# Single tiles of edges, later loads and another order at three turns of a four-layer graph network kernel

## The chip, the cores and the metric

One core of a Trainium2 chip runs the whole kernel in one launch. Its engines are TensorE (matmuls, PE in the rows), VectorE (DVE), ScalarE (ACT), GpSimd (POOL) and SyncE (SP, which here only issues DMAs); 16 DMA engines serve the core. The metric is the device time of one execution in microseconds, as the median over runs. Lower is better.

## What is computed

A graph of 1250 nodes with 1024 features and 20000 edges (sorted by target) goes through four layers, each with a residual. In every layer h = relu(layernorm(x)).

```python
W = jnp.zeros((1024, 1024)).at[src, dst].add(edge_weight)      # only indices below 1024
x = x + h @ W.T + bias                                          # layer 0
x = x + sage(relu(sage(h)))                                     # layer 1, two SAGE steps
x = x + relu(segment_sum((h @ Wg)[src] * norm, dst) + b)        # layer 2, GCN
# layer 3, relational: one weight per edge type, then a gate
u = h @ root + bias
for r in range(8):
    mask = (edge_type == r)
    mean = segment_sum(h[src] * mask[:, None], dst) / max(count_r, 1)
    u = u + mean @ weight[r]
z = concat([u, h]) @ w_gate + b_gate
x = x + tanh(u) * z + h * (1 - z)
```

## The kernel before

**Products.** The nodes lie in TILES = 10 tiles of 128 rows (the last has 98). Every product is made in float32r with both operands split into a high and a low part, so one product over a chunk k of 128 features is three matmuls (hi x hi, hi x lo, lo x hi) of 512 columns. The work is a list of BLOCKS: a weight matrix and one half of its 512 columns. A group is one tile of one block, 24 matmuls; a group has PARTS = 4 places of six matmuls. Places number the work of all engines: TensorE, VectorE, ScalarE and SyncE each run through the same places in their own program, and tables such as EDGE_AT, TAKE_AT, NORM_AT and weight_prep say what an engine does at a place. Nothing is scheduled by a tool: the order in the code is the order on each engine, and semaphores tie the engines together. Groups write the banks 3, 4 and 5 in turn.

**Turning.** Before each layer the rows h are transposed on TensorE (turn, in three chunks of tiles), copied by ScalarE (turn_hi) and subtracted by VectorE (turn_lo) to give hT_hi and hT_lo. Three turn banks (0 to 2) are in turn, so the fourth transpose waits for the first turn_lo. Weights are split in the same way (split_wide_hi on ScalarE, split_wide_lo on VectorE, line 1564) from raw, a ring of 12 slots that SyncE fills.

**Layer 0.** Its matrix is scattered together in DRAM by GpSimd, so its product runs in four PASSES over the features, as they come; the last pass is chunk 7 alone, three matmuls for each of the 20 half tiles, and VectorE adds each into acc (take_edge, line 1610). Then follow per tile the statistics (take_moments), the scale and shift (take_norm) and ScalarE's relu (h_tile), which the first transposes of layer 1 wait for. idle() runs products into an unused bank.

**Sums over neighbours.** In the SAGE steps and the GCN the sum over neighbours is a product with a matrix of counts, which GpSimd scatters in two tables in DRAM. For each tile d of targets SyncE loads one block of each (counts_raw and land), VectorE adds them, and TensorE multiplies by it (sum_counts, 40 matmuls per d). In the first such sums SyncE also loads ten pieces of x1 into y_raw, for the block self1.

**Layer 3.** The relations' products h @ weight[r] are stored to ytab. Edges are sorted by target tile into tiles of 128 edges, so that one tile of edges has targets in one tile of nodes; to save additions they are laid out in PAIRS of tiles. In two passes (one per half of the columns) GpSimd gathers 128 message rows per tile (msg), ScalarE and VectorE scale and split them (split_msg_hi, split_msg_lo, line 1715) and make a one-hot matrix, TensorE sums them (sum_edges, two matmuls a tile, four into one bank for a pair), and VectorE adds the bank into acc at an address that it loads from to_r (add_edges, line 1698). The first pass lies beside the relations' groups, the second beside root and gate_x: 147 places. In the first part of the second pass VectorE also adds the root product (add_root, line 1706). Before all that, acc is set to the bias by ten loads (acc_init, line 798). Then u is turned, multiplied (gate_u) and combined by GpSimd and VectorE (final).

Of the kernel before, what the change touches and what calls it, by code (L numbers as in the profile page):

```python
# [11 lines left out]
P = 128  # L12
# [50 lines left out]
LAST_IN = [6, 7, 0, 1, 2, 7, 6, 5, 4, 3, 7, 6, 5, 4]  # L63
# [21 lines left out]

TAKEN_BEFORE, LAST_USE = {}, {}
# [16 lines left out]

PAIRS = (EDGES + TILES * (2 * P - 1)) // (2 * P)
EDGE_TILES = 2 * PAIRS
# [46 lines left out]
for _p in range(PLACES):  # L152
    for _i in EDGE_AT[_p - 1]:
        if _i % 2:
            ADD_NO["edge", _i // 2] = len(ADD_NO) + 1
    if ROOT <= TAKE_AT.get(_p, 0) < GATE_X:
        ADD_NO["root", TAKE_AT[_p]] = len(ADD_NO) + 1
assert len(ADD_NO) == 2 * PAIRS + GATE_X - ROOT
# [71 lines left out]


# [4 lines left out]


def weights_at(group):
    return [j for part in range(PARTS) for j in weight_prep(PARTS * group + part)]
# [7 lines left out]
def build(nc, x, src, dst, etype, eweight, b0, self0, neigh0, b10, self1, neigh1, b11, gcn, b2, rel,  # L247
# [10 lines left out]
    to_tab = nc.dram_tensor("to_tab", (1, PAIRS), I32, kind="Internal").ap()  # L258
# [12 lines left out]
    with ctx:  # L271
# [114 lines left out]
        to_f = prep("to_f", [P, PAIRS], FP32)  # L386
        to_i = prep("to_i", [P, PAIRS], I32)
        base_of = prep("base_of", [P, TILES], FP32)
        row_count = prep("row_count", [P, TILES], BF16)
        pairs_of = prep("pairs_of", [P, TILES], FP32)  # L390
        count_i = prep("count_i", [P, TILES], I32)
        first_pair = [prep(f"first_pair{i}", [P, TILES], FP32) for i in range(2)]
        hot_tile_at = at[0]
        started = prep("started", [P, PAIRS, TILES], FP32)
# [37 lines left out]
        to_r = prep("to_r", [1, PAIRS], I32)  # L432
# [4 lines left out]
        assert idx_end <= top[0]  # L437
# [9 lines left out]
        tile_to = prep("tile_to", [P, PAIRS], I32)  # L447
        tile_to_f = prep("tile_to_f", [P, PAIRS], FP32)
# [185 lines left out]
        def _(sp):  # L634
# [80 lines left out]
            def sums(a):  # L715
# [44 lines left out]
            for group in range(EDGE_GROUPS, GATE_U + 1):  # L760
# [23 lines left out]
                if group == REL:  # L784
# [6 lines left out]
                    sp.dma_start(tile_to[:, :], to_tab.to_broadcast((P, PAIRS))).then_inc(code_in, 16)  # L791
# [116 lines left out]
        def _(act):  # L908
# [204 lines left out]
        def _(pe):  # L1113
# [762 lines left out]
```

## Time and profile before

| | us |
|---|---|
| median of 3 runs (2572.87 to 2573.92) | 2573.33 |
| the profiled execution | 2575.24 |
| span of its trace | 2573.5 |
| TensorE busy | 2502.0 (97%) |
| VectorE busy | 1229.0 (48%) |
| ScalarE busy | 861.9 (33%) |
| GpSimd busy | 1350.3 (52%) |

A busy time counts an engine's own instructions. TensorE's row says little of its pace, since matmuls overlap: one of 512 columns lasts 0.39 us in a row and the next starts 0.23 us later at full clock. The stretches named here, in us from the span's start: layer 0 to 302, the first layer's neighbour sums 542 to 639, relations from 1235, second pass of edges 2154 to 2438, gate_u from 2445.

### The profile page before, as it was taken

The page shows a single profiled execution, that of the slowest core. Times are in us where ns is not written, and L with a number is a line of the kernel's source. Part 1 is how long each engine was busy: PE and PEld are TensorE (multiplying, and loading weights), DVE is VectorE, ACT ScalarE, POOL GpSimd, SP SyncE. Part 2 cuts the span into 40 slices and gives each one's busy share as a digit, 9 for nine tenths or more (in the row PEclk, how much of TensorE's full clock was granted, in tenths as well). Part 3 has the DMA queues.
Part 4 walks back from the last instruction along what each step waited for, and adds up shares of the span by engine and source line. Part 5 has one row for each costly group of instructions (what it writes and reads, how often), then busy time and mean ns, then how long its engine had stood idle before and what let it go on. Part 6 is the DMA issues. An engine that isn't in the chain of part 4 may idle for free.

```text
span 2573.5 us, 32332 instructions
## 1 busy us (share of the span) xinstructions
PE 2502.0 (97%) x11778; PEld 1981.4 (77%) x11778; DVE 1229.0 (48%) x2254; ACT 861.9 (33%) x1724; POOL 1350.3 (52%) x1078
## 2 busy tenths in 40 slices
PE   7779999999999999999999999999999999999999
PEld 3348687887888878888788888888888887888877
DVE  7785867233341452374010100345444455777676
ACT  4551320211212123213121111333333335788742
POOL 6888888888777200000777400344344444666467
PEclk9889999999999999999999999999999999999999
DMA  6654532455322351372432222455555555667644
GB/s 217 174 124 58 130 33 34 65 128 128 53 54 64 105 177 47 114 247 83 143 110 85 81 77 81 151 165 164 163 163 164 166 161 160 192 205 225 174 151 138
DMA packets 186527, 331.77 MB, mean 129 GB/s; under 512 B 73080, under 2 KB 73960, under 8 KB 186374
## 3 DMA queue, kind: packets, MB, share of 16 engines
q1 hardware_dynamic: 102038, 236.92, 27.6%
q0 software_dynamic: 84160, 92.80, 18.2%
q8 instruction: 91, 1.49, 0.3%
q14 instruction: 62, 0.51, 0.1%
q10 hardware_dynamic: 176, 0.06, 0.0%
HBM read 241.10 MB, written 88.56 MB: 128 GB/s over the span
## 4 chain that ended last, share of the span: by engine, by line
PE 86%; POOL 7%; issue 3%; DVE 2%; DMA 2%; ACT 0%; SPq 0%; DVEq 0%; POOLq 0%
PE bank L1115 86%; POOL wtab L856 7%; DMA raw<-in_L_gnn_weight 0%; DVE acc L1610 0%; DMA wtab<-wsum,idx 0%; DMA land<-atab 0%; DVE partial L1538 0%; DVE wide L1564 0%; DVE hT_lo L1555 0%; DMA ytab<-stage 0%; DMA msg<-ytab,row_r 0%; ACT hT_hi L961 0%; DMA raw<-wtab 0%; DVE same L1437 0%; ACT wide L969 0%
## 5 line engine op out<-in xcount | busy, mean ns | idle before, releaser
L1115 PE MATMUL bank<-wide,hT_hi 128*128 128x512 f32 (+1 forms) x5440 | 1696.9, 393 | 11.0 <-DVE wide L1564 8.7
L1115 PEld LDWEIGHTS bank<-wide,hT_hi 128*128 128x128 f32 (+1 forms) x5440 | 999.0, 186 | 243.1 <-issue 6.0
L1115 PE MATMUL bank<-wide,hT_lo 128*128 128x512 f32 (+1 forms) x2720 | 1063.2, 391 | 0.0
L891 POOL DMA_INDIRECT msg<-ytab,row_r x352 | 390.4, 1109 | 587.7 <-DVE split L1715 338.3
L1115 PEld LDWEIGHTS bank<-wide,hT_lo 128*128 128x128 f32 (+1 forms) x2720 | 504.4, 185 | 117.7
L1564 DVE TENSOR_TENSOR wide<-raw,wide 128x512 fp32r<-128x512 f32 x272 | 186.5, 705 | 495.8 <-ACT wide L969 495.4
L981 ACT ACTIVATE stage<-bank 128x512 f32<-128x512 f32 (+1 forms) x180 | 107.4, 597 | 664.8 <-PE bank L1115 656.2
L856 POOL DMA_INDIRECT atab<-cnt_a,idx x157 | 267.8, 1706 | 47.9 <-issue 46.9
L1715 DVE SCALAR_TENSOR_TENSOR split<-msg,inv_r,split 128x512 fp32r<-128x512 f32 x352 | 261.4, 749 | 41.6 <-ACT one_hot L1033 33.0
L1698 DVE TENSOR_TENSOR acc<-bank,acc 128x512 f32 x176 | 121.6, 691 | 292.3 <-PE bank L1115 290.2
L856 POOL DMA_INDIRECT wtab<-wsum,idx x132 | 217.1, 1645 | 54.2 <-issue 39.0
L969 ACT ACTIVATE wide<-raw 128x512 fp32r<-128x512 f32 x272 | 163.8, 623 | 232.2 <-DMA raw<-in_L_gnn_W_neigh 101.2
L880 POOL DMA_INDIRECT inv_r<-inv_tab,inv_at x176 | 173.5, 986 | 95.8 <-issue 56.2
L1115 PE MATMUL bank<-split,one_hot 128*128 128x512 f32 x704 | 217.6, 396 | 0.8 <-DVE split L1715 0.8
L870 POOL DMA_INDIRECT edge_tab<-edge_code,edge_pos x157 | 161.9, 1031 | 50.5 <-issue 50.5
L875 POOL IOTA iota_ri<- 128x128 int32 x1 | 0.2, 230 | 326.4 <-DVE acc L1644 326.4
L1115 PEld LDWEIGHTS bank<-split,one_hot 128*128 128x128 f32 x704 | 132.0, 188 | 31.1 <-DVE split L1715 1.2
L1115 PE MATMUL bank<-hT_lo,counts 128*128 128x512 f32 (+1 forms) x600 | 144.4, 395 | 3.0 <-DVE counts L1622 3.0
L1115 PE MATMUL bank<-hT_hi,counts 128*128 128x512 f32 (+1 forms) x600 | 142.7, 392 | 0.0
L1115 PEld LDWEIGHTS bank<-hT_lo,counts 128*128 128x128 f32 (+1 forms) x600 | 112.2, 187 | 30.9 <-issue 4.2
L1115 PEld LDWEIGHTS bank<-hT_hi,counts 128*128 128x128 f32 (+1 forms) x600 | 111.2, 185 | 26.5
L1555 DVE TENSOR_TENSOR hT_lo<-bank,hT_hi 128x512 fp32r<-128x512 f32 (+2 forms) x144 | 81.3, 588 | 105.2 <-ACT hT_hi L961 104.9
(202 smaller groups left out, 1861.5 us busy)
## 6 DMA issues: line engine op xcount, KB each, us to landing
ytab<-stage SPq DMA_DIRECT2D x144, 256.0 KB, 2.5
raw<-in_L_gnn_weight SPq DMA_DIRECT2D x128, 256.0 KB, 5.2
counts_raw<-atab SPq DMA_DIRECT2D x30, 640.0 KB, 4.2
land<-atab SPq DMA_DIRECT2D x30, 640.0 KB, 6.1
x<-acc SPq DMA_DIRECT2D x27, 512.0 KB, 5.4
atab<-zeros SPq DMA_DIRECT2D x20, 640.0 KB
wtab<-zeros SPq DMA_DIRECT2D x2, 4096.0 KB, 18.2
raw<-wtab SPq DMA_DIRECT2D x32, 256.0 KB, 3.9
```

Of the source, the lines that this page charges most:

```text
L856: pool.indirect_dma_start(out=tabs[j], out_offset=bass.IndirectOffsetOnAxis(ap=idx[:, m, t:t + 1], axis=0), in_=val[:, t - first_col:t - f ...
L870: pool.indirect_dma_start(out=edge_tab, out_offset=bass.IndirectOffsetOnAxis(ap=edge_pos[:, t:t + 1], axis=0), in_=edge_code[:, t:t + 1], ...
L875: pool.iota(iota_ri[:, :], pattern=[[1, P]], base=1, channel_multiplier=0).then_inc(lanes_ready, 1)
L880: pool.indirect_dma_start(out=inv_r[:, t:t + 1], out_offset=None, in_=inv_tab, in_offset=bass.IndirectOffsetOnAxis(ap=inv_at[:, t:t + 1], ...
L891: pool.indirect_dma_start(out=msg[:, i % MSG_SLOTS, :], out_offset=None, in_=ytab[half], in_offset=bass.IndirectOffsetOnAxis(ap=row_r[:, t ...
L969: nc.scalar.activation(wide_of(j, 0), raw_of(j), ACT.Copy).then_inc(wide_hi, 1)
L981: nc.scalar.activation(stage[0:r, i % STAGE_SLOTS, :], bank[0:r, :], ACT.Copy).then_inc(evicted, 1)
L1115: return nc.tensor.matmul(o, l, r, start=start, stop=stop, **kw)
L1555: V.tensor_tensor(hT_lo[:, f, cols], turn_bank[unit % 3][:, 0:WIDTH[c]], hT_hi[:, f, cols].bitcast(FP32), ALU.subtract).then_inc(turned_lo, 1)
L1564: V.tensor_tensor(wide_of(j, 1), raw_of(j), wide_of(j, 0).bitcast(FP32), ALU.subtract).then_inc(wide_lo, 1)
L1698: V.tensor_tensor(into, banks[6 + pair % 2][:, :], into, ALU.add).then_inc(acc_step, 1)
L1715: V.scalar_tensor_tensor(out=split[:, at_slot, 1, :], in0=msg[:, i % MSG_SLOTS, :], scalar=inv_r[:, t:t + 1], in1=split[:, at_slot, 0, :]. ...
```

## The change

- **Edges in single tiles.** PAIRS is gone. EDGE_TILES is what single tiles need, 166 instead of 176, and VectorE adds every tile on its own. The two banks 6 and 7 go in turn by tile, not by pair. The tables that place the edges are made for tiles.
- **Loads spread.** The ten x1 loads go from behind the block d = 3 to behind d = 5 to 11 (X1_AT). The ten bias loads into acc go from one burst at group REL + 6 to one a group at REL + 10 to REL + 19.
- **u ahead of weights.** In the groups of gate_u the splits of weights follow the turning of u place by place, on ScalarE and VectorE.
- **Last products of layer 0.** The products of tiles 8 and 9 in the last pass are issued by TensorE between the transposes of layer 1 (LATE: tile 8 at place 0, tile 9 at place 1), and taken by VectorE at places 0 and 2. VectorE takes one half tile beside each of the first four statistics, and the rest behind them. The banks of the last half tiles differ (LAST_IN), and TensorE waits for two of VectorE's additions around its fill.

```diff
-LAST_IN = [6, 7, 0, 1, 2, 7, 6, 5, 4, 3, 7, 6, 5, 4]
+LAST_IN = [6, 7, 0, 1, 2, 7, 6, 5, 4, 3, 7, 6, 7, 6]
...
+LATE = {8: (0, 0), 9: (1, 2)}
...
-PAIRS = (EDGES + TILES * (2 * P - 1)) // (2 * P)
-EDGE_TILES = 2 * PAIRS
+EDGE_TILES = (EDGES + TILES * (P - 1)) // P
...
+X1_AT = {5: [0], 6: [1], 7: [2, 3], 8: [4, 5], 9: [6, 7], 10: [8], 11: [9]}
...
-                    if a == 0 and d == 3:
+                    if a == 0 and d >= 5:
+
                         sp.wait_ge(y0_lo, TILES)
-                        for n in range(TILES):
+                        for n in X1_AT[d]:
                             sp.wait_ge(*stored_by(0, n))
                             load_x1(n, 0)
...
-                if group == REL + 6:
+                if REL + TILES <= group < REL + 2 * TILES:
                     sp.wait_ge(turned, 5 * UNITS)
-                    for i in range(TILES):
-                        sp.dma_start(acc[:, i, :], all_rows(b3)).then_inc(acc_init, 16)
+                    sp.dma_start(acc[:, n, :], all_rows(b3)).then_inc(acc_init, 16)
...
             for i in range(2 * TILES):
-                for j in weights_at(GATE_U + i):
-                    split_wide_hi(j)
                 for p in range(PARTS * (GATE_U + i), PARTS * (GATE_U + i + 1)):
                     for t, c, f in TURN_AT.get(p, ()):
                         turn_hi(t, c, f)
+                    for j in weight_prep(p):
+                        split_wide_hi(j)
                 gate_terms(i)
...
             def sum_edges(i):
-                pair, second = divmod(i, 2)
-                bank = banks[6 + pair % 2]
-                if second == 0 and pair >= 2:
-                    pe.wait_ge(acc_step, ADD_NO["edge", pair - 2])
+                bank = banks[6 + i % 2]
+                if i >= 2:
+                    pe.wait_ge(acc_step, ADD_NO["edge", i - 2])
                 pe.wait_ge(split_ready, i + 1)
-                mm(bank[:, :], one_hot[:, i % SPLIT_SLOTS, :], split[:, i % SPLIT_SLOTS, 0, :], second == 0, False)
-                mm(bank[:, :], one_hot[:, i % SPLIT_SLOTS, :], split[:, i % SPLIT_SLOTS, 1, :], False, second == 1).then_inc(summed, 1)
+                mm(bank[:, :], one_hot[:, i % SPLIT_SLOTS, :], split[:, i % SPLIT_SLOTS, 0, :], True, False)
+                mm(bank[:, :], one_hot[:, i % SPLIT_SLOTS, :], split[:, i % SPLIT_SLOTS, 1, :], False, True).then_inc(summed, 1)
...
-                edge_group(i, n, half, PASSES[i])
-            idle(TURN_FILL, 2)
+                if i < len(PASSES) - 1 or n not in LATE:
+                    edge_group(i, n, half, PASSES[i])
+
+            pe.wait_ge(acc_done, ACC_NO["edge", (len(PASSES) - 1, 4, 0)])
+            idle(TURN_FILL, 0)
+            pe.wait_ge(acc_done, ACC_NO["edge", (len(PASSES) - 1, 5, 0)])
...
+                    for n, (made, _) in LATE.items():
+                        if p == PARTS * EDGE_GROUPS + made:
+                            for half in range(2):
+                                edge_group(len(PASSES) - 1, n, half, PASSES[-1])
...
-            def add_edges(pair):
-                half, at_pair = divmod(pair, PAIRS)
-                no = ADD_NO["edge", pair]
-                to = dve.value_load(to_r[0:1, at_pair:at_pair + 1], min_val=0, max_val=(TILES - 1) * FEATURES)
+            def add_edges(i):
+                half, t = divmod(i, EDGE_TILES)
+                no = ADD_NO["edge", i]
+                to = dve.value_load(to_r[0:1, t:t + 1], min_val=0, max_val=(TILES - 1) * FEATURES)
...
-                dve.wait_ge(summed, 2 * pair + 2)
+                dve.wait_ge(summed, i + 1)
...
-            for n, ahead, behind in ((0, ((4, 0), (4, 1)), ()), (1, ((5, 0), (5, 1)), ((6, 0),)), (2, ((6, 1), (7, 0)), ()), (3, ((7, 1),), ())):
+            for n, tile, half in ((0, 4, 0), (1, 4, 1), (2, 5, 0), (3, 5, 1)):
                 take_moments(1, n)
-                for tile, half in ahead:
-                    take_edge(last, tile, (half,))
+                take_edge(last, tile, (half,))
                 take_norm(1, n)
-                for tile, half in behind:
-                    take_edge(last, tile, (half,))
+            for tile in (6, 7):
+                take_edge(last, tile)
```

VectorE's order moves at the first and at the last of these. In the second pass of the edges, where a root product is added (bank 3), it reads before:

```order
L1698 TENSOR_TENSOR acc_53<-bank7,acc_53 128x512
L1715 SCALAR_TENSOR_TENSOR split_142<-msg_137,inv_r_157,split_142 128x512
L1706 TENSOR_TENSOR acc_53<-bank3,acc_53 128x512
L1715 SCALAR_TENSOR_TENSOR split_142<-msg_137,inv_r_157,split_142 128x512 x2
L1691 TENSOR_LOAD to_r_141
L1691 ISA x2
L1698 ISA
L1698 TENSOR_TENSOR acc_53<-bank6,acc_53 128x512
```

and now, at the same kind of place:

```order
L1701 TENSOR_TENSOR acc_53<-bank6,acc_53 128x512
L1694 TENSOR_LOAD to_r_141
L1694 ISA x2
L1701 ISA
L1701 TENSOR_TENSOR acc_53<-bank7,acc_53 128x512
L1709 TENSOR_TENSOR acc_53<-bank3,acc_53 128x512
L1718 SCALAR_TENSOR_TENSOR split_142<-msg_137,inv_r_157,split_142 128x512
L1694 TENSOR_LOAD to_r_141
L1694 ISA x2
L1701 ISA
L1701 TENSOR_TENSOR acc_53<-bank6,acc_53 128x512
```

Every tile has its own TENSOR_LOAD of an address (to_r) and addition from bank 6 or 7; two of them can follow each other, with the root addition behind.

At the turn between layer 0 and 1, from the first half tile behind turn_lo (hT_lo) to the statistics of tile 4 (BN_STATS), VectorE has before:

```order
L1610 TENSOR_TENSOR acc_53<-bank7,acc_53 128x512
L1610 TENSOR_TENSOR acc_53<-bank6,acc_53 128x512
L1610 TENSOR_TENSOR acc_53<-bank5,acc_53 98x512
L1555 TENSOR_TENSOR hT_lo_50<-bank1,hT_hi_49 128x512
L1555 TENSOR_TENSOR hT_lo_50<-bank2,hT_hi_49 128x512
L1610 TENSOR_TENSOR acc_53<-bank4,acc_53 98x512
L1555 TENSOR_TENSOR hT_lo_50<-bank0,hT_hi_49 128x512
L1555 TENSOR_TENSOR hT_lo_50<-bank1,hT_hi_49 128x512
L1538 BN_STATS partial_62<-acc_53 128x6 x2
```

and now:

```order
L1615 TENSOR_TENSOR acc_53<-bank7,acc_53 128x512
L1615 TENSOR_TENSOR acc_53<-bank6,acc_53 128x512
L1560 TENSOR_TENSOR hT_lo_50<-bank1,hT_hi_49 128x512
L1560 TENSOR_TENSOR hT_lo_50<-bank2,hT_hi_49 128x512
L1560 TENSOR_TENSOR hT_lo_50<-bank0,hT_hi_49 128x512
L1560 TENSOR_TENSOR hT_lo_50<-bank1,hT_hi_49 128x512
L1615 TENSOR_TENSOR acc_53<-bank7,acc_53 98x512
L1615 TENSOR_TENSOR acc_53<-bank6,acc_53 98x512
L1543 BN_STATS partial_62<-acc_53 128x6 x2
```

The additions of tile 9 (98 rows) went from either side of two turn_lo to the place directly ahead of the statistics of tile 4.

On SyncE, in the first sums over neighbours, behind the second table's block for d = 3, it reads before:

```order
L700 DMA land<-atab 128x1280
L707 DMA y_raw<-x 128x512 x9
L707 DMA y_raw<-x 98x512
L660 TENSOR_LOAD quads_to
L660 ISA x2
L695 DMA counts_raw<-atab 128x1280
```

and now, behind the block for d = 5 (the first of seven such places):

```order
L698 DMA land<-atab 128x1280
L705 DMA y_raw<-x 128x512
L658 TENSOR_LOAD quads_to
L658 ISA x2
L693 DMA counts_raw<-atab 128x1280
```

Nine loads of 128 rows and one of 98 stood between two blocks; now it is one, later two, and four behind the last block.

## Rows read from the trace of the kernel before

**Rows 1.** The page, chain that ended last: share of the span by engine

```profile
PE 86%; POOL 7%; issue 3%; DVE 2%; DMA 2%; ACT 0%; SPq 0%; DVEq 0%; POOLq 0%
```

**Rows 2.** Windows: stretch, length, busy PE PEld DVE ACT POOL (count), clock, DMA, GB/s

```profile
2154.00:2438.00 284.00, 283.74 (x1226) 228.48 (x1227) 211.18 (x309) 228.33 (x567) 177.41 (x171) 1.00 0.68 199
```

**Rows 3.** Timeline of TensorE, first pass of edges: start, us, what, count

```profile
1901.15 0.63 PE L1115 MATMUL bank<-wide,hT_hi 128*128 128x512 f32 x2
...
1902.53 0.63 PE L1115 MATMUL bank<-split,one_hot 128*128 128x512 f32 x2
1903.00 0.63 PE L1115 MATMUL bank<-wide,hT_hi 128*128 128x512 f32 x2
```

**Rows 4.** Timeline of VectorE in the second pass of edges, root half

```profile
2268.89 0.82 DVE L1715 SCALAR_TENSOR_TENSOR split<-msg,inv_r,split 128x512 fp32r<-128x512 f32 x1 [1.03 <-ACT one_hot L1033]
2270.07 0.69 DVE L1698 TENSOR_TENSOR acc<-bank,acc 128x512 f32 x1 [0.37 <-issue]
2270.87 0.69 DVE L1706 TENSOR_TENSOR acc<-bank,acc 128x512 f32<-128x512 f32 x1
2271.48 0.74 DVE L1715 SCALAR_TENSOR_TENSOR split<-msg,inv_r,split 128x512 fp32r<-128x512 f32 x1
2272.14 0.69 DVE L1698 TENSOR_TENSOR acc<-bank,acc 128x512 f32 x1
2272.74 0.74 DVE L1715 SCALAR_TENSOR_TENSOR split<-msg,inv_r,split 128x512 fp32r<-128x512 f32 x1
```

**Rows 5.** Timeline at the turn between layers 0 and 1, TensorE then VectorE

```profile
297.00 0.74 PE L1115 MATMUL bank<-wide,hT_hi 128*128 128x512 f32 x2 [0.89 <-DVE acc L1610]
...
304.28 1.53 PE L1115 MATMUL bank<-ident,h_rows 128*128 128x128 f32 x12 [1.39 <-ACT h_rows L956]
306.35 0.66 PE L1115 MATMUL bank<-ident,h_rows 128*128 128x128 f32 x4 [0.54 <-DVE hT_lo L1555]
...
321.60 0.55 PE L1115 MATMUL bank<-ident,acc 128*128 128x128 f32 x3 [0.53 <-ACT acc L956]
...
302.79 0.16 DVE L1548 SCALAR_TENSOR_TENSOR shift<-moments,scale 128x1 f32<-128x1 f32 x1
...
313.06 1.27 DVE L1538 BATCH_NORM_STATS2 partial<-acc 128x6 f32<-128x512 f32 x2
```

**Rows 6.** First neighbour sums: SyncE, chain, page's land loads, TensorE's waits, window of clock

```profile
562.18 5.68 SPq L707 DMA_DIRECT2D y_raw<-x  x10
...
570.98 9.60 DMA land<-atab
...
land<-atab SPq DMA_DIRECT2D x30, 640.0 KB, 6.1
...
PE bank L1115 <- DVE counts L1622: 3.0, 2, 2.5
...
582.00:586.00 4.00, 3.69 (x9) 2.94 (x10) 1.43 (x3) 1.58 (x2) 3.39 (x3) 0.57 0.91 267
```

**Rows 7.** Start of the relations: SyncE, chain, TensorE's waits from 1180 to 1640

```profile
1215.96 7.42 SPq L798 DMA_DIRECT2D acc<-in_L_gnn_bias  x10
...
1231.69 10.99 DMA raw<-in_L_gnn_weight
...
PE bank L1115 <- DVE wide L1564: 1.9, 2, 1.4
```

**Rows 8.** Gate_u: VectorE, TensorE, window of clock; last of GpSimd and TensorE

```profile
2446.31 2.50 DVE L1564 TENSOR_TENSOR wide<-raw,wide 128x512 fp32r<-128x512 f32 x4 [7.17 <-ACT wide L969]
...
2449.47 1.00 PE L1115 MATMUL bank<-ident,acc 128*128 128x128 f32 x4 [3.03 <-DVE hT_lo L1555]
...
2449.00:2454.00 5.00, 4.54 (x19) 3.86 (x20) 2.30 (x4) 1.32 (x3) 0.00 (x0) 0.66 0.81 293
...
2562.17 1.29 POOL L904 TENSOR_TENSOR x_rows<-x_rows,h_rows 98x512 f32<-98x512 f32 x1
...
2568.09 0.40 PE L1115 MATMUL bank<-wide,hT_lo 128*98 128x512 f32 x1
```

More of the change, by code:

```diff
@@ L229 @@
 LAST_ROWS = EDGE_COLS - P
+X1_AT = {5: [0], 6: [1], 7: [2, 3], 8: [4, 5], 9: [6, 7], 10: [8], 11: [9]}
 FILL = 4
 LAST_FILL, TURN_FILL = 14, 6
-def weights_at(group):
-    return [j for part in range(PARTS) for j in weight_prep(PARTS * group + part)]
 def staged(group):
@@ L385, in build @@
         lane_spare = prep("lane_spare", [P, 1], FP32)
-        to_f = prep("to_f", [P, PAIRS], FP32)
-        to_i = prep("to_i", [P, PAIRS], I32)
+        to_f = prep("to_f", [P, EDGE_TILES], FP32)
+        to_i = prep("to_i", [P, EDGE_TILES], I32)
         base_of = prep("base_of", [P, TILES], FP32)
         row_count = prep("row_count", [P, TILES], BF16)
-        pairs_of = prep("pairs_of", [P, TILES], FP32)
+        tiles_of = prep("tiles_of", [P, TILES], FP32)
         count_i = prep("count_i", [P, TILES], I32)
-        first_pair = [prep(f"first_pair{i}", [P, TILES], FP32) for i in range(2)]
+        first_tile = [prep(f"first_tile{i}", [P, TILES], FP32) for i in range(2)]
         hot_tile_at = at[0]
-        started = prep("started", [P, PAIRS, TILES], FP32)
+        started = prep("started", [P, EDGE_TILES, TILES], BF16)
         assert at[0] <= land_at
@@ L431, in build @@
         iota_r = prep("iota_r", [P, P], FP32)
-        to_r = prep("to_r", [1, PAIRS], I32)
+        to_r = prep("to_r", [1, EDGE_TILES], I32)
         split_at = at[0]
@@ L1468, in place_edges @@
                     dve.wait_ge(places_summed, 1)
-                    link(V.tensor_scalar(count_i[:, :], deg_bank[:, TILES:2 * TILES], float(2 * P - 1), None, ALU.add))
-                    link(V.tensor_scalar(count_i[:, :], count_i[:, :], 8, None, ALU.logical_shift_right))
-                    link(V.tensor_copy(pairs_of[:, :], count_i[:, :]))
-                    first, by, turn = pairs_of, 1, 0
+                    link(V.tensor_scalar(count_i[:, :], deg_bank[:, TILES:2 * TILES], float(P - 1), None, ALU.add))
+                    link(V.tensor_scalar(count_i[:, :], count_i[:, :], 7, None, ALU.logical_shift_right))
+                    link(V.tensor_copy(tiles_of[:, :], count_i[:, :]))
+                    first, by, turn = tiles_of, 1, 0
                     while by < TILES:
-                        then = first_pair[turn]
+                        then = first_tile[turn]
                         V.tensor_copy(then[:, 0:by], first[:, 0:by])
@@ L1695, in add_edges @@
                     dve.wait_ge(acc_step, no - 1)
-                dve.wait_ge(summed, 2 * pair + 2)
+                dve.wait_ge(summed, i + 1)
                 into = flat[:, bass.ds(to + HALF * half, HALF)]
-                V.tensor_tensor(into, banks[6 + pair % 2][:, :], into, ALU.add).then_inc(acc_step, 1)
+                V.tensor_tensor(into, banks[6 + i % 2][:, :], into, ALU.add).then_inc(acc_step, 1)
             def add_root(group):
@@ L1819, in _ @@
                         turn_lo(t, c, f)
-                    for tile, half in {PARTS * EDGE_GROUPS: ((8, 0), (8, 1), (9, 0)), PARTS * EDGE_GROUPS + 1: ((9, 1),)}.get(p, ()):
-                        take_edge(last, tile, (half,))
+                    for n, (_, at) in LATE.items():
+                        if p == PARTS * EDGE_GROUPS + at:
+                            take_edge(last, n)
                     if part == PARTS - 1 and group in SUMS_AT:
@@ L1844, in _ @@
             for i in range(2 * TILES):
-                for j in weights_at(GATE_U + i):
-                    split_wide_lo(j)
                 for p in range(PARTS * (GATE_U + i), PARTS * (GATE_U + i + 1)):
@@ L1849, in _ @@
                         turn_lo(t, c, f)
+                    for j in weight_prep(p):
+                        split_wide_lo(j)
                 if i:
```

32 lines of the change are left out of this document (14 added, 18 removed).

## The prediction, made before the change was run

> **What bounds the kernel now.** I read four views, from coarse to fine. The page's chain of work that ended last puts 86% of the span on TensorE [rows 1]; from 322 us on the chain is TensorE but for a few breaks. So the change can pay in two ways only: fewer matmuls where TensorE runs without gaps, or a shorter break. The waits by stretch and the chain in order of time then give the breaks: one at the turn from the first product to the next layer (283 to 322 us), one in the first sums over neighbours (580 us), one at the start of the relations' weights (1240 us), one at the start of gate_u (2446 us). The view by windows gives the clock there, and the timeline the pace of single instructions. The profiled execution took 2575.2 us, 1.9 above the median of the three runs (2573.3); I make the sum as a difference and take it off the median.
>
> **Edges in single tiles.** Pairs make 88 x 2 = 176 tiles, single tiles (20000 + 10 x 127) / 128 = 166, so each of the two passes loses 10 tiles of two matmuls. Two such matmuls step TensorE by 0.47 us (1902.53 to 1903.00) [rows 3]. TensorE waits for nothing in the second pass: 283.7 us busy in 284 at full clock [rows 2]. 20 x 0.47 = **9.4 us off**. Ten gathers of reciprocals, 20 gathers of messages and 20 splits on ScalarE and VectorE fall away beside it and bring nothing more.
>
> What pays for it is VectorE: 332 additions into acc instead of 176, each with its load of an address from to_r. In the second pass that is 166 instead of 88. In program order split to addition is 0.66 us, addition to split 0.60, addition to root addition 0.80 [rows 4]. After the change a place (six wide matmuls, 1.38 us [rows 3], and 166/147 = 1.13 tiles) lasts 1.38 + 1.13 x 0.47 = 1.91 us, the pass 147 places = 281 us. VectorE has 166 x 1.26 = 209 us, some 18 root additions x 0.80 = 14 and some 30 weight splits x 0.60 = 18: 241 us, 86%. In the half with the root product (72 places = 138 us, 82 tiles) it is 103 + 14 + 8 = 125 us, 91%. It fits, but each iteration now begins with a wait for TensorE's last tile, where before every second one did. VectorE's splits stand one place ahead of their use, so it may run late by more than a place's worth before TensorE stops; a split is wanted 1.91 + 1.38 us after the last tile that VectorE waits for, less some 0.3 us for the hand-over, so 3.0 us. Only where two additions, a root addition, a split and a weight split meet (0.60 + 0.80 + 0.80 + 0.66 + 0.60 = 3.5 us) do I see TensorE wait. I take **1.0 us on** for that, bounds 0 and 7. The upper bound is a tile at 1.5 us in the root half, between the 1.26 of a row without waits and the exposed case below.
>
> Whether the address load is hidden decides this. Behind a split that had to wait, the addition came 1.18 us after the split's start (2268.89 to 2270.07, 0.37 of it "issue"), not 0.66 [rows 4]: there the load was exposed. The Trainium skill (Advanced Engine Details and Errata, Sequencer Loop and Engine Queue Depths) says that the sequencer pushes engine instructions into a queue, eight deep on VectorE, and works on control instructions while they wait. By that rule the 156 added loads cost nothing and the 1.0 us would be 0 (2555.5 in all); the row with 0.37 us of issue shows that it doesn't always hold. The first pass has 0.54 tiles to a place, so VectorE has three quarters of its time for other work; nothing is added there.
>
> **The ten x1 loads of the first sums.** They stand between the blocks of counts for d = 3 and d = 4 on the SyncE queue; the land load behind them took 9.60 us against 6.1 in the median, and TensorE waited 3.0 us in two pieces, 2.5 the longer [rows 6]. Behind that gap the clock fell to the lower of its two levels (1.2 GHz, 0.50 in the profile): mean 0.57 over the 4 us from 582, so 1.7 us of progress lost [rows 6]. Spread one to four behind the blocks d = 5 to 9, each group moves at most 1 MB in a step of 40 matmuls, 9.2 us. **4.7 us off** (3.0 + 1.7), bounds 3 and 4.7. Their readers come at the self1 sums, some 20 us after the last of them.
>
> **The ten bias loads into acc.** Before, they are one burst at 1216 us; the relations' weights queued behind it took 10.99 us, and TensorE waited 1.9 us for the splits of them [rows 7]. The burst moves one load a group to ten later groups, behind the weights. **1.9 us off**, bounds 1 and 1.9; the first addition that needs the bias is 70 groups away.
>
> **u split ahead of weights.** Before, four weight splits (2.50 us from 2446.31) stand on VectorE ahead of the first hT_lo, and TensorE waits 3.03 us with its fourth transpose [rows 8]; then the clock's mean is 0.66 for 5 us, 1.7 us lost [rows 8]. After, hT_lo comes first; what is left is the wait of a turn without weights ahead, 0.54 us at 306.35 [rows 5]. The splits for k = 5 to 7 now come between transposes and may be 0.5 us late for their matmuls. 3.03 - 0.54 + 1.7 - 0.5 = **3.7 us off**, bounds 2.4 and 4.2. What is late next is GpSimd: its last addition starts at 2562.17 (and lasts 1.29), TensorE's last matmul at 2568.09 [rows 8]. So there are some 4.6 us of room, and 3.7 just fits even if GpSimd gains nothing.
>
> **The turn between the first two layers.** Here I expect a loss. VectorE's statistics of tiles 0 to 3 now carry four additions instead of eight, so the last shift (302.79 [rows 5]) comes 4 x 0.60 = 2.4 us earlier, and the first transposes at 301.9 instead of 304.28. But TensorE is not bound by that alone. The twelve matmuls of tiles 8 and 9 (12 x 0.23 = 2.8 us), which stood in its gap before the turn, stand after it. So the later transposes of the group come 0.3 us later than now. And both additions of tile 9 come directly ahead of the statistics of tile 4 (313.06 [rows 5]), where before none did: 2 x 0.60. That chain on VectorE ends in the transposes of the second chunk at 321.60, for which TensorE waits already [rows 5]: 0.3 + 1.2 = 1.5 us on. TensorE also stands still in one piece: before, its last tiles wait 0.89 us at 297.00 and more behind it; now the tiles end at 296.1, the fill of six matmuls at 297.5, and the next work is at 301.9, 4.4 us. The two gaps of 2.5 and 3.0 us above brought a half clock; this one may too, partly while TensorE idles: 0.3 us more. **1.8 us on**, bounds 2.4 off (the early transposes decide) and 3.5 on.
>
> **Nothing.** The table of starts grows from 88 x 10 to 166 x 10 elements, two longer instructions on VectorE in neigh0; a group there is 24 matmuls, 5.5 us, and three banks of them cover it.
>
> **Sum.** -9.4 + 1.0 - 4.7 - 1.9 - 3.7 + 1.8 = -16.9 us: 2573.3 - 16.9 = 2556.4, called **2556.5 us**.
>
> **Rivals.**
> 1. VectorE sets the pace of the second pass (slower). The mechanism is the exposed address load: a tile costs 1.18 + 0.60 = 1.78 us. VectorE needs 166 x 1.78 + 32 = 327 us against TensorE's 281: 46 us on, 2573.3 - 17.9 + 46 = 2601. It decides from (281 - 32) / 166 = 1.50 us a tile on. For it: the row at 2270.07. Against it: the load is exposed behind a wait for ScalarE, and a VectorE that runs late no longer waits for ScalarE. Chance 6%.
> 2. VectorE is late in the root half only, from (138 - 22) / 82 = 1.41 us a tile on; at 1.5 us it costs 7 instead of 1: about 2562. Chance 15%.
> 3. The turn gains its 2.4 us: 2556.4 - 4.2 = 2552. For it: the chain of work runs through VectorE from 286 to 304. Against: the wait at 321.60. Chance 14%.
> 4. A new wait takes half of what the loads and u give back (late weights of gate_u, x1 loads that delay a block of counts): 10.3 x 0.5 on, but at most 4: about 2560. Chance 11%.
> 5. The loads or the order do nothing measurable where the waits are, and the tiles alone count: 2573.3 - 8.4 + 1.8 = 2567. Chance 4%.
>
> **How the numbers follow.** The forecast, 2554 to 2559, gets 50%. With rivals 3 and 4 it is 75%, with the part of rival 2 below 2563 some 85%: the range is 2551 to 2563. A measurement can tell about 0.2%, 5.1 us, from no change. Faster by more than that is all but rival 1 and the far end of rivals 2 and 5: 0.91; within it 0.03; slower 0.06.
>
> **What would show it.** The matmuls on split must be 664 instead of 704, and TensorE busy without breaks in the second pass; a wait for VectorE's acc or split of over 5 us there is rival 2, and VectorE above 98% busy is rival 1. At the sums the waits for counts should be gone and the clock stay at 1.0; the same at the relations' start without clock. At gate_u the fourth transpose should wait about 0.5 us. At the first turn one gap above 4 us should stand before the transposes and a wait of 1.5 us or more ahead of the second chunk; if that wait is gone, my loss there is wrong. The time is wrong above all if a tile on VectorE costs more than 1.41 us.

## The result, and the profile after

| | before | after |
|---|---|---|
| median of the runs | 2573.35 us (2569.38 to 2576.63, 16 runs) | 2566.39 us (2562.74 to 2569.75, 16 runs) |
| profiled execution, its span | 2575.24, 2573.5 | 2566.29, 2564.5 |

The ratio is 0.9973, 95% interval 0.9966 to 0.9979: faster by 7.0 us. Forecast were 2556.5 in 2551 to 2563, faster by 16.9. The direction was right, the size and the range were not.

The page of the kernel after: busy time by engine, the chain by line, and three groups (count, busy, mean ns, idle before and whom it was for).

```profile
PE 2495.4 (97%) x11724; PEld 1973.1 (77%) x11738; DVE 1306.9 (51%) x2380; ACT 845.0 (33%) x1684; POOL 1288.2 (50%) x1048
...
PE bank L1113 85%; POOL wtab L854 7%; DMA land<-atab 1%; DMA wtab<-wsum,idx 1%; DVE partial L1543 0%; DVE acc L1615 0%; DVE wide L1569 0%; DVE hT_lo L1560 0%; DMA ytab<-stage 0%; DVE split L1718 0%; DMA msg<-ytab,row_r 0%; ACT hT_hi L959 0%
...
L1701 DVE TENSOR_TENSOR acc<-bank,acc 128x512 f32 x332 | 228.9, 690 | 245.6 <-PE bank L1113 240.8
...
L1718 DVE SCALAR_TENSOR_TENSOR split<-msg,inv_r,split 128x512 fp32r<-128x512 f32 x332 | 245.7, 744 | 6.7 <-ACT one_hot L1031 6.7
...
L1113 PE MATMUL bank<-split,one_hot 128*128 128x512 f32 x664 | 207.4, 397 | 2.1 <-DVE split L1718 1.5
```

The matmuls on split are 664 instead of 704 and the additions into acc (L1701) 332 instead of 176, as the prediction announced. VectorE's splits (L1718) still wait for ScalarE now and then, so VectorE does not set the pace (rival 1). TensorE has 85% of the chain, before 86% [rows 1]. Next, windows of the kernel after: length, busy time, then PEclk.

```profile
core 0: us, PE busy (x) PEld busy (x) DVE busy (x) ACT busy (x) POOL busy (x), PEclk, DMA share, GB/s
296.00:304.00 8.00, 3.54 (x17) 2.96 (x17) 7.14 (x18) 4.92 (x7) 6.78 (x5) 0.72 0.66 196
304.00:312.00 8.00, 8.00 (x39) 6.67 (x38) 5.05 (x8) 2.87 (x5) 6.48 (x6) 0.85 0.58 132
560.00:600.00 40.00, 40.00 (x176) 32.65 (x175) 15.69 (x17) 5.80 (x7) 33.53 (x22) 1.00 0.60 148
582.00:586.00 4.00, 4.00 (x19) 3.29 (x19) 0.78 (x2) 1.58 (x2) 3.39 (x3) 1.00 0.72 214
1225.00:1245.00 20.00, 20.00 (x89) 15.87 (x88) 2.54 (x4) 3.87 (x7) 15.18 (x16) 1.00 0.61 207
2446.00:2451.00 5.00, 4.67 (x24) 3.59 (x23) 3.00 (x6) 3.40 (x6) 0.81 (x1) 1.00 0.72 218
```

From the third window on, the gaps of [rows 6 to 8] are gone: 40.00 of 40 us busy at the first sums, 1.00 where the clock stood at 0.57, 20.00 of 20 at the start of the relations, and at gate_u full clock where it was 0.66. The first two windows, the turn, are new: there the clock fell to 0.72 and 0.85. TensorE's timeline shows why (fill, transposes, transposes of the second chunk), and one more row the fourth transpose of gate_u:

```profile
296.04 1.52 PE L1113 MATMUL bank<-hT_hi 128*128 128x512 f32 x6
302.01 3.65 PE L1113 MATMUL bank<-ident,h_rows 128*128 128x128 f32 x16 [4.46 <-DVE acc L1615]
...
324.51 0.55 PE L1113 MATMUL bank<-ident,acc 128*128 128x128 f32 x3 [1.60 <-ACT acc L954]
```

```profile
2441.57 0.66 PE L1113 MATMUL bank<-ident,acc 128*128 128x128 f32 x4 [0.59 <-DVE hT_lo L1560]
```

The gap of 4.46 us is the one foreseen (4.4), and 1.60 stands where 0.53 stood [rows 5]. Gate_u waits 0.59, forecast 0.5 [rows 8]. At each forecast place the waits look as forecast; only the clock at the turn does not. So most of the missing microseconds had to lie where no long wait is listed. To find them I took the start of every one of the 8160 wide matmuls (those whose operand is wide) in both traces. They are the same work in both kernels, so the change of the distance between two of them dates every gain and loss:

| stretch, by wide matmuls | forecast | measured |
|---|---|---|
| turn between layers 0 and 1 | +1.8 | +2.8 |
| first sums (x1 loads) | -4.7 | -4.0 |
| third layer's counts | 0 | +0.5 |
| start of the relations (bias) | -1.9 | -2.5 |
| first pass of edges | -4.7 | -1.6 |
| second pass of edges | -3.7 | -0.8 |
| gate_u | -3.7 | -3.6 |
| all, with 0.1 before the turn | -16.9 | -9.0 |

(Each row is rounded by itself.) Of the 9.9 us that the result fell short of the forecast, 7.9 are in this table, 6.0 of them in the two passes. The other 2.0 is the profiled execution of before, 1.9 above its median, from which the forecast took its differences. Its stalls vary: e3 and e4 below, with the loads unchanged, lost 1.0 and 1.5 us less at the relations' start than it did.

All steps of TensorE in the two passes, from the start of one matmul to the start of the next, add up as follows. A long step is one over 245 ns.

| | first pass | second pass |
|---|---|---|
| 20 matmuls fewer, at 227 ns | -4.5 | -4.5 |
| what the steps up to 245 ns take over 227 | +3.0 | +0.7 |
| what the long steps take over 227 | 0 | +3.0 |
| all | -1.6 | -0.8 |

The matmuls fell away as forecast; both passes then gave most of it back, in two ways. The next section is about the second row, the one on the second pass about the third.

### The profile page after: what moved, and what is told of

Its sections match the earlier page's. It is cut to its first block, busy times and chain, and to the rows that moved or that the text cites. A ratio compares the mean times of both kernels' runs of the same rounds, so it can differ in the third digit from the quotient of the medians.

```text
span 2564.5 us, 33206 instructions
## 1 busy us (share of the span) xinstructions
PE 2495.4 (97%) x11724; PEld 1973.1 (77%) x11738; DVE 1306.9 (51%) x2380; ACT 845.0 (33%) x1684; POOL 1288.2 (50%) x1048
## 4 chain that ended last, share of the span: by engine, by line
PE 85%; POOL 7%; issue 3%; DVE 2%; DMA 2%; ACT 0%; DVEq 0%; SPq 0%; POOLq 0%
PE bank L1113 85%; POOL wtab L854 7%; DMA land<-atab 1%; DMA wtab<-wsum,idx 1%; DVE partial L1543 0%; DVE acc L1615 0%; DVE wide L1569 0%; DVE hT_lo L1560 0%; DMA ytab<-stage 0%; DVE split L1718 0%; DMA msg<-ytab,row_r 0%; ACT hT_hi L959 0%; DVE counts L1627 0%; DVEq L1694 0%; DVE acc L1701 0%
## 5 line engine op out<-in xcount | busy, mean ns | idle before, releaser
L889 POOL DMA_INDIRECT msg<-ytab,row_r x332 | 344.4, 1037 | 642.8 <-DVE split L1718 396.4
L1701 DVE TENSOR_TENSOR acc<-bank,acc 128x512 f32 x332 | 228.9, 690 | 245.6 <-PE bank L1113 240.8
L1718 DVE SCALAR_TENSOR_TENSOR split<-msg,inv_r,split 128x512 fp32r<-128x512 f32 x332 | 245.7, 744 | 6.7 <-ACT one_hot L1031 6.7
L878 POOL DMA_INDIRECT inv_r<-inv_tab,inv_at x166 | 162.9, 981 | 92.7 <-issue 53.1
L1113 PE MATMUL bank<-split,one_hot 128*128 128x512 f32 x664 | 207.4, 397 | 2.1 <-DVE split L1718 1.5
L1113 PEld LDWEIGHTS bank<-split,one_hot 128*128 128x128 f32 x664 | 123.4, 188 | 34.3 <-DVE acc L1701 3.7
```

What stands on the lines that cost most here:

```text
L878: pool.indirect_dma_start(out=inv_r[:, t:t + 1], out_offset=None, in_=inv_tab, in_offset=bass.IndirectOffsetOnAxis(ap=inv_at[:, t:t + 1], ...
L889: pool.indirect_dma_start(out=msg[:, i % MSG_SLOTS, :], out_offset=None, in_=ytab[half], in_offset=bass.IndirectOffsetOnAxis(ap=row_r[:, t ...
L1113: return nc.tensor.matmul(o, l, r, start=start, stop=stop, **kw)
L1701: V.tensor_tensor(into, banks[6 + i % 2][:, :], into, ALU.add).then_inc(acc_step, 1)
L1718: V.scalar_tensor_tensor(out=split[:, at_slot, 1, :], in0=msg[:, i % MSG_SLOTS, :], scalar=inv_r[:, t:t + 1], in1=split[:, at_slot, 0, :]. ...
```

## Experiments: why a tile saved less than its two matmuls

In the first pass TensorE waits for nothing, and yet it gains 1.6 instead of 4.7. The starts of single matmuls show why. Undisturbed wide matmuls follow each other every 227 ns in either kernel. Before, the steps behind the two matmuls of a tile and the three that follow are 236, 233, 234, 232 and 231 ns, 31 ns more in all. After, the disturbance runs through eleven matmuls and adds up to 52 ns where the next tile is two places away; where it is one place away, it is 45.8 ns against 31.5 before, 14 more. Three causes offered themselves: one more semaphore wait ahead of each second tile (theory B), VectorE's addition behind every tile (theory C), and the address of split (theory A), which moved by 320 bytes because to_r, which lies in front of it in SBUF (the core's memory on the chip), grew from 88 to 166 entries. The first run did the other four edits without the tiles.

**e1_rest.** Every edit but the tiles: the x1 loads, the bias loads, gate_u and the turn are changed on the kernel before, and pairs are kept.

> The changed kernel's other four edits on the kernel before, edges still in pairs (176 tiles a pass). By the marks of wide matmuls in the two traces these four are worth: turn +2.9, x1 loads -4.0, a new half microsecond at the third layer's counts +0.5, bias loads -2.5, u split first -3.9, together -7.0 of span; so by the theory that the missing time lies in the tiles, the time is 2573.3 - 7.0 = 2566.3, about that of the changed kernel, and the tiles alone are worth only 2 us. By the rival that the tiles gave their 8.4 us as predicted and the loads less than the traces show (the profiled run of before was 1.9 above its median), it is 2566.4 + 8.4 = 2574.8, no better than before.

2568.07 us, ratio to before 0.9983 (0.9974 to 0.9992): 5.1 us off. So the rival with 2574.8 falls. The tiles alone are worth the 1.7 us between it and the changed kernel (2.8 in the spans of the two traces), not 8.4.

**e2_split_back.** The changed kernel with split at the address of before:

```diff
-        to_r = prep("to_r", [1, EDGE_TILES], I32)
+        at[0] += 352
         split_at = at[0]
         split = prep("split", [P, SPLIT_SLOTS, 2, HALF], F32R)
+        to_r = prep("to_r", [1, EDGE_TILES], I32)
```

> The changed kernel with to_r (which grew from 88 to 166 entries) placed behind split, so that split begins at byte 211424 of a partition as before, not 320 bytes later. In the traces the two matmuls of an edge tile and the wide ones behind them take 52 ns more than the same number at the steady 227 ns, against 31 ns before; over 332 tiles that is 7.0 us. Theory A (the address of split makes the difference): 31 ns again, 2566.4 - 7.0 = 2559.4. Theory B (a semaphore wait now stands ahead of every tile on TensorE, before only of every second) and theory C (VectorE adds to acc behind every tile): 52 ns, 2566.4.

2561.86, ratio 0.9956 (0.9942 to 0.9969): 4.5 us faster than the changed kernel by moving one table 320 bytes. A tile is back at 31 ns. By the wide matmuls the first pass gains 3.3 us and the second 1.9, of which 0.8 are long steps. The forecast of 7.0 was too much, since 52 ns hold only where the next tile is two places away, and in the second pass it is mostly nearer.

**e3_split_moved.** The reverse, on before: `at[0] += 320` ahead of split.

> The kernel before with split 320 bytes later, as in the changed kernel, and nothing else. Theory A: 352 tiles x 21 ns = 7.4 us more, 2580.7. Theories B and C: 2573.3, 31 ns a tile.

2578.43, ratio 1.0018 (1.0009 to 1.0027): 5.3 us slower where 7.4 were expected, and the steps behind a tile are those of the changed kernel (3.2 us more in the first pass). With e2 this shows the cause, and theory C falls: neither the count of tiles nor VectorE's work differs here from before.

**e4_wait_each.** The kernel before with the wait ahead of both tiles of a pair (`if pair >= 2:` without `second == 0`).

> The kernel before with the wait for VectorE's addition ahead of both tiles of a pair, not of the first alone; the second wait is always met already, so only the instruction is added. Theory B: the 176 tiles that had none, or all 352 by the spread, cost 21 ns more: 3.7 to 7.4 us, 2577 to 2580.7. Theories A and C: 2573.3, 31 ns a tile.

2574.52, ratio 1.0004 (0.9995 to 1.0013), so no change, and 31 ns a tile. Theory B falls.

**e5_split_at_0** and **e6_split_at_64.** e2 without the padding of 352 bytes (e5), and with `at[0] += 64` in its place (e6).

> As e2_split_back (2561.9 us, a tile 31 ns over the steady pace), but split begins at byte 211072, a multiple of 128; in e2_split_back (31 ns) its remainder by 128 is 96, in the changed kernel (52 ns) 32. Theory A1 (the table should start on a multiple of 128, as wide does): fewer than 31 ns a tile, between 0 and 31; at half of it 332 x 16 = 5 us off, 2557, at 0 it is 10 us off, 2551.6. Theory A2 (only certain addresses are bad, the rest alike): 31 ns, 2561.9. Theory A3 (every remainder has its own phase): anything between 0 and 52 ns.

> As e5_split_at_0 with split 64 bytes later, remainder 64 by 128. Theory A1: 31 ns or more a tile over the steady 227; theory A2: 31; theory A3: anything between 0 and 52 ns. One look: the span of a tile in the trace decides, not the time.

e5: 2554.08, ratio 0.992 (0.9906 to 0.9933), 7.8 us under e2. All steps at a tile are 227 ns. At 0 ns a tile 10 us were expected; against that, the long steps of the second pass grew by 2.1 us (30 of them instead of 20). e6: 20 ns a tile, 2558.07 in its one run.

**e7_all_32_later.** split stays where e2 has it, and the tables ahead of it, those of the wide matmuls among them, start 32 bytes later (`eps` is placed first, and the padding is 320 bytes instead of 352).

> As e2_split_back, with split where it is there, but hT_hi, hT_lo, wide, acc and y begin 32 bytes later (eps, one small column, is placed ahead of them). If the remainder of an operand's address sets TensorE's step for every matmul, the wide matmuls leave their steady 227 ns: 8160 of them at 2 to 4 ns more are 16 to 33 us, 2578 to 2595. If it only matters where TensorE goes from one table to another, between 0 and 21 ns a tile, at most 7 us: 2562 to 2569.

The wide matmuls stay at 227 ns, and a tile costs 20 ns instead of e2's 31, although split did not move. 2559.68 in one run. TensorE's timeline shows all this with two decimals. Here are tiles of which each stands two places (14 matmuls) behind the one above, in the kernel before, in the changed kernel, in e5 and in e7:

```profile
1699.17 0.63 PE L1115 MATMUL bank<-split,one_hot 128*128 128x512 f32 x2
...
1702.38 0.63 PE L1115 MATMUL bank<-split,one_hot 128*128 128x512 f32 x2
...
1705.59 0.63 PE L1115 MATMUL bank<-split,one_hot 128*128 128x512 f32 x2
```

```profile
1699.24 0.63 PE L1113 MATMUL bank<-split,one_hot 128*128 128x512 f32 x2
...
1702.48 0.63 PE L1113 MATMUL bank<-split,one_hot 128*128 128x512 f32 x2
...
1705.71 0.63 PE L1113 MATMUL bank<-split,one_hot 128*128 128x512 f32 x2
...
1708.94 0.63 PE L1113 MATMUL bank<-split,one_hot 128*128 128x512 f32 x2
```

```profile
1698.17 0.62 PE L1113 MATMUL bank<-split,one_hot 128*128 128x512 f32 x2
...
1701.35 0.61 PE L1113 MATMUL bank<-split,one_hot 128*128 128x512 f32 x2
...
1704.52 0.62 PE L1113 MATMUL bank<-split,one_hot 128*128 128x512 f32 x2
...
1707.69 0.62 PE L1113 MATMUL bank<-split,one_hot 128*128 128x512 f32 x2
```

```profile
1699.81 0.64 PE L1114 MATMUL bank<-split,one_hot 128*128 128x512 f32 x2
...
1703.00 0.63 PE L1114 MATMUL bank<-split,one_hot 128*128 128x512 f32 x2
...
1706.20 0.63 PE L1114 MATMUL bank<-split,one_hot 128*128 128x512 f32 x2
...
1709.39 0.63 PE L1114 MATMUL bank<-split,one_hot 128*128 128x512 f32 x2
```

Before, two such steps take 6.42 us, and 28 matmuls at 227 ns are 6.36. Three steps take 9.70 us after, 9.52 in e5 and 9.58 in e7, and 42 matmuls at 227 ns are 9.53. Put together (bytes):

| kernel | split, remainder by 128 | wide, remainder by 128 | difference by 128 | difference by 256 | extra a tile |
|---|---|---|---|---|---|
| e5, e10 | 0 | 0 | 0 | 0 | 0 ns |
| e6 | 64 | 0 | 64 | 64 | 20 ns |
| e7 | 96 | 32 | 64 | 64 | 20 ns |
| before, e2 | 96 | 0 | 96 | 96 | 31 ns |
| after, e3 | 32 | 0 | 32 | 160 | 52 ns |

What counts is how split lies relative to the tables of the wide matmuls. Which of them (wide, hT_hi, hT_lo; one_hot moved with them too) was not told apart. The runs also leave the period open. I had counted by 128 bytes, and then 32 is worse than 64 and 96. Counted by 256, the same five rows are in order: 0, 64, 96 and 160 bytes cost 0, 20, 31 and 52 ns, 0.31 to 0.33 ns a byte. No run has a difference, such as 32 or 128 bytes by 256, that would decide between the two. The Trainium skill (Advanced Engine Details and Errata, SBUF Cachelines) tells of lines of 16 bytes in SBUF; every start here is a multiple of 32 bytes, so by that rule all five rows would be alike. The runs do not agree.

**e10_before_aligned.** Does it hold without the change? This is the kernel before with to_r behind split, without padding.

> The kernel before with to_r behind split, so that split begins at byte 211072 as in e5_split_at_0, and nothing else. If the rule holds that a tile costs 31 ns more than its two steps only because split and wide begin at different remainders by 128, the 352 tiles give back 352 x 31 = 10.9 us of 2573.4: 2562.5. If e5's gain needed anything else of the changed kernel, 2573.

2564.05, ratio 0.9964 (0.9953 to 0.9975), 8.9 us off where 10.9 were expected (10.6 by the steps up to 245 ns in the two passes of its trace): two microseconds more than the whole change brought, from an exchange of two lines.

## Experiments: the turn

**e8_turn_undone.** This is e2 with the turn of before.

> As e2_split_back, but the turn between the first two layers is that of the kernel before (banks, the order of VectorE's additions, all of the last products ahead of the transposes, one fill of six). By the marks of the traces (step of the turn +2.8 in the changed kernel against before, both with a wait of 1 us at 285.6; +3.5 in e2_split_back against e4_wait_each, both without) it is 2.8 to 3.5 us off: 2558.4 to 2559.1. By the prediction's term it would be 1.8: 2560.1. By its rival that the turn gains 2.4: 2564.3.

2558.65, 3.2 us faster than e2. So the new turn costs 3.2 us, and the rival that it gains falls.

**e11_turn_mended.** On e5:

```diff
-LAST_FILL, TURN_FILL = 14, 6
+LAST_FILL, TURN_FILL = 14, 24
-LATE = {8: (0, 0), 9: (1, 2)}
+LATE = {8: (0, 0), 9: (1, 3)}
```

with tile 9's additions behind `take_norm` of tile 4.

> As e5_split_at_0 (2554.1), with two edits at the turn: 24 fill matmuls instead of 6 ahead of the transposes, so that TensorE's gap of 4.5 us shrinks to some 0.4, and tile 9's two additions behind the statistics and the norm of tile 4 on VectorE. Theory: the half clock after the gap (five steps of 0.42 us and the transposes) costs 1.2 to 2 us, seen at the mark of the twentieth group, and the additions another 1.1 (wait 1.6 back to 0.5), seen at the mark of the twenty-third: 2551 to 2552. Rival (the loss comes from the 12 products that now stand behind the first transposes, whatever the clock): at most the 1.1, 2553 or more. By the prediction's split it would be 0.3 and 1.2: 2552.6.

2553.16, 0.9 under e5, less than the spread of their runs. The turn itself, from wide matmul 440 to 720 (of which no other stall is part), tells it apart: 80.1 us before, 83.0 after, 83.7 in e2 and e5, 80.1 in e8, 81.5 in e11. First the windows of e5 with PEclk, then the timeline of e11 and its windows:

```profile
296.00:304.00 8.00, 3.54 (x17) 2.92 (x16) 7.10 (x20) 4.92 (x6) 6.78 (x5) 0.84 0.65 185
304.00:312.00 8.00, 8.00 (x36) 6.63 (x35) 5.25 (x8) 2.88 (x5) 6.56 (x5) 0.74 0.63 143
```

```profile
296.00 5.60 PE L1113 MATMUL bank<-hT_hi 128*128 128x512 f32 x24
301.99 1.50 PE L1113 MATMUL bank<-ident,h_rows 128*128 128x128 f32 x12 [0.39 <-DVE acc L1615]
```

```profile
296.00:304.00 8.00, 7.10 (x37) 5.61 (x35) 7.59 (x19) 5.67 (x8) 6.78 (x5) 1.00 0.66 196
304.00:312.00 8.00, 7.97 (x45) 6.73 (x46) 4.35 (x7) 2.36 (x5) 6.47 (x6) 1.00 0.57 132
```

The transposes start no earlier, and the clock stays at 1.00 where it was 0.84 and 0.74. So the half clock after the gap cost 2.1 us in e5 and 83.0 - 81.5 = 1.4 in the changed kernel, whose mean clock from 304 to 312 us was 0.85. The 12 products behind the first transposes are still there, so they are not what cost this. The other edit told nothing: the additions of tile 9 now stand between the norm of tile 4 and the statistics of tile 5, still ahead of the norm of tile 6 for which the second chunk waits (1.57 us in e11, 1.60 in the changed kernel). It moved them too little, and that they cost 1.2 us is argued, not shown.

## Experiments: VectorE in the second pass

**e9_no_address_load.** This is e5 with `into = acc[:, 0, HALF * half:HALF * (half + 1)]` and no `value_load`: it leaves out the address, so all sums land in one block of acc.

> As e5_split_at_0 (2554.1 us), but VectorE adds every edge tile to the first block of acc, at an address fixed in the program, so the 332 loads of an address from to_r fall away (the sums land in the wrong rows; sizes, counts and order of all other work stay). In the second pass of e5 TensorE waits 5.6 us in 30 steps of over 245 ns, where the prediction had 1.0. Theory V1 (the load of the address is partly exposed on VectorE and makes it late, the prediction's rivals 1 and 2): at most 1.5 us of steps over 245 ns are left and the time is 2549.5 to 2550.5. Theory V2 (VectorE's additions and splits alone are late where two tiles follow each other, the load is hidden): 4.5 to 5.6 us are left, 2553 to 2554.1.

2552.64, 1.4 under e5, but the runs of the two overlap. In the traces, of 5.6 us in long steps 3.3 are left, between the two theories. The same pass has 5.0 us of long steps in the traces of e11 and e12, so 1.7 to 2.3 us come with the address load. The Trainium skill (Advanced Engine Details and Errata, Sequencer Loop) lets control instructions run while queued work goes on. By that rule nothing would change without the loads; these 1.7 to 2.3 us do not agree with it. What is the rest? Here are the window of the changed kernel's second pass, the weight loads of TensorE (PEld) in it by what they waited for, and a double (two tiles in one place) in the timelines of TensorE and of VectorE:

```profile
2150.00:2434.00 284.00, 283.09 (x1212) 224.80 (x1213) 248.37 (x378) 218.68 (x537) 162.52 (x161) 1.00 0.63 189
...
PEld bank L1113 <- DVE acc L1701: 3.7, 11, 0.8
```

```profile
2296.84 0.63 PE L1113 MATMUL bank<-split,one_hot 128*128 128x512 f32 x2
...
2298.69 1.49 PE L1113 MATMUL bank<-split,one_hot 128*128 128x512 f32 x4
2300.02 0.61 PE L1113 MATMUL bank<-wide,hT_hi 128*128 128x512 f32 x2
```

```profile
2296.18 0.68 DVE L1569 TENSOR_TENSOR wide<-raw,wide 128x512 fp32r<-128x512 f32 x1
2296.78 0.68 DVE L1701 TENSOR_TENSOR acc<-bank,acc 128x512 f32 x1
2297.39 1.40 DVE L1718 SCALAR_TENSOR_TENSOR split<-msg,inv_r,split 128x512 fp32r<-128x512 f32 x2
2298.71 0.68 DVE L1701 TENSOR_TENSOR acc<-bank,acc 128x512 f32 x1
2299.31 0.74 DVE L1718 SCALAR_TENSOR_TENSOR split<-msg,inv_r,split 128x512 fp32r<-128x512 f32 x1
```

Four matmuls from 2298.69 take 1.33 us to the next start instead of 0.93. Both splits are done at 2298.79. What ends last is the addition of the tile before (2298.71 + 0.68), and it frees the bank that the second tile of the double wants. With pairs, TensorE waited for the addition of two pairs before.

**e13_third_bank** and **e14_best_third_bank.** On the changed kernel and on e12:

```diff
-                bank = banks[6 + i % 2]
-                if i >= 2:
-                    pe.wait_ge(acc_step, ADD_NO["edge", i - 2])
+                bank = banks[(6, 7, 0)[i % 3]]
+                if i >= 3:
+                    pe.wait_ge(acc_step, ADD_NO["edge", i - 3])
```

> The changed kernel, but edge tiles go through three banks (6, 7 and 0, free between two turns) instead of two, so TensorE waits for the addition of the tile three before, not two before. In the changed kernel's second pass 4.3 us lie in 22 steps of over 245 ns, 19 of them inside doubles (two tiles in one place), and the view of waits has 3.7 us of TensorE's weight loads waiting for VectorE's additions. Theory K1 (a bank of one tile, freed only by the addition behind it, is what VectorE is late for): at most 1.5 us of such steps are left, 2566.4 - 2.8 = 2563.6 or a little above. Theory K2 (the splits are late, the banks do not matter): 4 us are left, 2566.4.

> The same edit on e12_best (2551.4; 5.0 us in 29 steps of over 245 ns in the second pass, 25 of them inside doubles). Theory K1: at most 1.5 us left, 2547.9. Theory K2: 5 us left, 2551.4.

e13: 2564.58, ratio 0.9966 (0.9954 to 0.9979), 1.8 under the changed kernel, though the intervals of the two ratios overlap. The trace is clearer: the second pass is 3.1 us shorter. Of 4.3 us in 22 long steps 1.2 in 6 are left, and the list of TensorE's weight loads no longer has the additions:

```profile
PEld bank L1113 <- issue: 1.9, 4, 0.9
PEld bank L1113 <- DVE hT_lo L1560: 0.8, 1, 0.8
```

K1 holds for the changed kernel. e14: 2547.93, ratio 0.9902 (0.9887 to 0.9917), 3.4 us under e12, near K1's time. But 3.9 us in 21 long steps are left of 5.0, where K1 allowed 1.5, and the pass is 1.3 us shorter: K1 fails there on its own sign, and some 2 us between the two medians are not explained by it. The trace cannot explain them, for it is of e14's slowest run (2551.16) and holds 2.4 us of waits for split weights ahead of the turn that e12's does not. TensorE has no extra at a tile in these two kernels, and in e14 it waits for VectorE's splits themselves:

```profile
PE bank L1110 <- DVE split L1707: 1.9, 3, 0.8
```

**e12_best.** The changed kernel with before's turn and split at byte 211072, that is e5 with before's turn.

> The changed kernel with the turn of the kernel before and split at byte 211072, so single tiles, spread loads and u first are kept and the two things that cost are taken away: 2554.1 - 3.2 (e2_split_back against e8_turn_undone) = 2550.9 if both gains add; 2552 or more if VectorE, late already in the second pass, or a load takes part of it back.

2551.38, ratio 0.9919 (0.9905 to 0.9933), 2.7 under e5 where 3.2 were expected. With the third bank (e14) it is the fastest of all, 25.6 us under before and 18.5 under the changed kernel.

## Why the prediction was wrong, step by step

- **Edges in single tiles, -9.4: the step that failed.** The 20 tiles are gone, and TensorE's 40 matmuls with them (9.1 us at the steady step). But the term priced what was taken away and left the price of the 332 tiles that stay as it was. They became dearer by up to 21 ns each, 4.4 us in the two passes (e2, without long steps). [Rows 3] held a sign that a tile disturbs the pace: its two matmuls and the six wide ones behind took 0.47 and 1.38 us, not 0.45 and 1.36. The change held the cause: to_r grew, and split stands behind it. Under "Nothing" only VectorE's longer instructions were weighed, not that growing tables push others on; the address of split was put at nothing without a reason.
- **VectorE in the second pass, +1.0: mis-sized.** Long steps cost 4.3 us after and 1.3 before: 3.0, inside the bounds of 0 to 7. The 1.3 of before lie at 2152 to 2154 us, just ahead of the window of [rows 2] that shows no wait. VectorE's load came out as added up: 248.37 us busy of 284, 87%, forecast 86%. The mechanism was right in part: VectorE runs late at doubles, and the load of the address has its share (e9). The working asked when a split must be ready and left out when a bank must be free. In the changed kernel the bank was most of what bound (e13: 3.1 us). Rival 1 did not come; rival 2 only with part of its size, and by banks more than by splits.
- **x1 loads, -4.7 and bias loads, -1.9.** They gave 4.0 and 2.5 by the wide matmuls, and the waits and the low clock are gone as forecast. x1 came out 0.7 short, and 2.5 is above the upper bound of 1.9, but what the bias burst costs varies from run to run (e3 and e4 above).
- **u ahead of weights, -3.7.** It gave 3.6, with a wait of 0.59; the cover held, and GpSimd ended before TensorE.
- **The turn, +1.8: a term too small.** It cost 2.8 by the marks of the wide matmuls and 3.2 in the runs (e8). The half clock was sized at 0.3 and was 1.4 to 2.1. The other parts, 0.3 and 1.2, fit the 1.4 us that e11 leaves over before, but no run took them apart. Rival 3, the gain, did not come.
- **Rivals 4 and 5.** 4 named late weights and counts; there the trace shows 0.5 us at the third layer's counts, but e3 and e4, which leave the loads alone, show 1.3 and 0.8 in the same place, so it is no effect of the change. 5 gave 2567, close to the result by luck and for the opposite reason: it had the tiles alone count, and in fact the loads and u gave 10.1 us and the tiles 2.4.
- **The range.** The direction was right, and the upper end of 2563 was too low by 3.4. The errors of the tiles, of VectorE and of the turn all went to the slower side. The bounds of VectorE and the turn allowed for theirs; TensorE's own step had no bounds at all.

## What to carry to other kernels

When an edit changes the size of any table, see which tables behind it move, and compare the steps of single instructions, not only waits: a cost spread over thousands of matmuls appears in no list of waits. Taking work away brings its time only if the work that stays keeps its price and its buffers: halving what a bank holds also halves the distance to the addition that frees it. Where short gaps are drawn together into one, look at the clock behind it: here one of 4.46 us cost a clock that gaps of 0.9, 1.0 and 1.4 us had not.

## What the runs showed that I had not expected

- TensorE's step at a change from one table to another depended on how the tables' starts differ: 0, 20, 31 and 52 ns a tile at differences of 0, 64, 96 and 160 bytes counted by 256 (the last is 32 counted by 128; the runs allow either period), while wide matmuls away from a tile stayed at 227 ns with their tables 32 bytes further (e7). The disturbance lasts through up to eleven matmuls, nine of which do not touch the moved table.
- A gap of 4.46 us was followed by a stretch at the lower clock (mean 0.72 over the 8 us that hold it, then 0.85); with the same gap filled but for 0.39 us it stayed at 1.00. Before, waits of 0.9, 1.0 and 1.4 us with work between them left it at 1.00.
